# Half-sparse attention's threshold search and the experts' inner layer: who adds the marks, and in which number format

### What does this kernel compute?

```python
def _L0_attn_ref(x, W_qkv, b_qkv, W_out, b_out):
    qkv = x @ W_qkv + b_qkv
    q, k, v = qkv[..., :64], qkv[..., 64:128], qkv[..., 128:]
    scores = jnp.einsum('bqd,bkd->bqk', q, k) / jnp.sqrt(jnp.float32(64))
    topk = int(0.5 * scores.shape[-1])
    thr = jax.lax.top_k(scores, topk)[0][..., -1:]
    sparse_mask = (scores >= thr).astype(scores.dtype)
    attn = jax.nn.softmax(scores * sparse_mask, axis=-1)
    return jnp.einsum('bqk,bkd->bqd', attn, v) @ W_out + b_out

def _L1_ffn_ref(x, gate_w, gate_b, w1, b1, w2, b2, gamma, beta):
    gate_logits = x @ gate_w + gate_b
    topk_vals, topk_idx = jax.lax.top_k(gate_logits, 2)
    topk_w = jax.nn.softmax(topk_vals, axis=-1)
    h = jax.nn.relu(jnp.einsum('bsh,ehf->bsef', x, w1) + b1)
    expert_out = jnp.einsum('bsef,efh->bseh', h, w2) + b2
    ...  # weighted sum of the two chosen, residual, layer norm
```

### Which lines change?

In the attention stage VectorE now only writes 0/1 marks (bf16) for tiles 0 to 4 in all 26 rounds. TensorE adds the eight strips of 132 columns of a tile's marks in PSUM by eight products with a unit matrix, and VectorE reduces the 132 columns that are left, for two groups of tiles (0 to 2, and 3 with 4), with the candidates of each group worked out apart. ScalarE counts tiles 5 to 8 in all rounds. The program of TensorE goes by rounds, scores and transposes have one PSUM buffer instead of two, and the product with the values is turned: two strips of 64 partitions that are copied out and joined by one more product. In the experts' stage the hidden layer is one fp32 product on 64 rows, the lower half of the array for even experts and the upper for odd ones, and the splitting is replaced by one copy.

```diff
 ROUNDS = 26
 PIECE = 352
-COUPLES = ((2, 0), (3, 1))
-LONE = 4
-HANDED_AT = 12
-FIELD = 2048.0
-ROUNDER = 1.5 * 2.0 ** 34
+GROUPS = ((0, 1, 2), (3, 4))
+MARKED = 5
+ACT_GROUPS = ((5, 6), (7, 8))
+WIDE = SEQ // 8
 SLACK = 2.0 ** -13
-def act_tiles(r):
-    return ((5, 6), (7, 8)) if r < HANDED_AT else ((LONE, 5, 6), (7, 8))
...
-        both = k.sb("both", [128, 2])
-        ps_s = k.ps("ps_s", [128, 2, 3, 512])
-        ps_m = k.ps("ps_m", [128, 2, 512])
+        ot = k.sb("ot", [128, 128])
+        ps_s = k.ps("ps_s", [128, 3, 512])
+        ps_m = k.ps("ps_m", [128, 3, 512])
+        ps_n = k.ps("ps_n", [128, 2, 512])
...
+        def scores(pe, t):
+            n = height(t)
+            if t == 0:
+                pe.wait_ge(s_kt, 1)
+            else:
+                pe.wait_ge(s_sk, t)
             for c in range(3):
...
+                last = pe.matmul(ps_s[0:n, c, 0:PIECE], qt[:, 128 * t:128 * t + n],
+                                 kt[:, PIECE * c:PIECE * (c + 1)], start=True, stop=True)
+            last.then_inc(s_s, 1)
...
         def mix(pe, of, t):
             n = height(t)
             pe.wait_ge(s_ptk, t + 1)
-            if t >= 2:
-                pe.wait_ge(s_y, t - 1)
+            if t >= 1:
+                pe.wait_ge(s_ok, t)
             for c in range(NT):
-                m = height(c)
-                last = pe.matmul(ps_m[0:n, t % 2, 0:C], pt[0:m, t % 2, c, 0:n], v[0:m, of, c], start=c == 0, stop=c == NT - 1)
+                m, strip = height(c), slice(C * (c % 2), C * (c % 2) + C)
+                last = pe.matmul(ps_m[strip, 0, 0:n], v[0:m, of, c], pt[0:m, t % 2, c, 0:n], start=c < 2, stop=c >= NT - 2)
+                if c == NT - 2:
+                    last.then_inc(s_o2, 1)
             last.then_inc(s_o, 1)
+        def keep_outputs(act, t):
+            n = height(t)
+            act.wait_ge(s_o, t + 1)
+            act.wait_ge(s_o2, t + 1)
+            if t >= 1:
+                act.wait_ge(s_b, t)
+            act.activation(ot[:, 0:n], ps_m[:, 0, 0:n], ACT.Copy).then_inc(s_ok, 1)
+        def turn_back(pe, t):
+            n = height(t)
+            pe.wait_ge(s_ok, t + 1)
+            if t >= 1:
+                pe.wait_ge(s_y, t)
+            pe.matmul(ps_m[0:n, 1, 0:C], ot[:, 0:n], both[:], start=True, stop=True).then_inc(s_b, 1)
...
-        def count_pairs(dve, of, r):
...
-        def count_lone(dve, of):
...
-        def halve(dve, chain, of, r):
...
+        NORM_AT = NT
+        TURN_AT = NORM_AT + 2
+        QUERIES_AT = TURN_AT + 1
+        KEYS_AT = QUERIES_AT + 1
+        SCORES_AT = KEYS_AT + 1
+        RESIDUAL_AT = 16
+        def mark(dve, of, t):
+            dve.tensor_scalar(marks[:, t], s[:, of, t], cand[:, of, t:t + 1], None, ALU.is_ge).then_inc(s_mk, 1)
+        def add_marks(pe, r, t):
+            g = 0 if t in GROUPS[0] else 1
+            pe.wait_ge(s_mk, MARKED * r + t + 1)
+            at = WIDE * (t - GROUPS[g][0])
+            for c in range(8):
+                last = pe.matmul(ps_n[:, g, at:at + WIDE], eyeb[:], marks[:, t, WIDE * c:WIDE * (c + 1)], start=c == 0, stop=c == 7)
+            if t == GROUPS[g][-1]:
+                last.then_inc(s_n[g], 1)
+        def members(g):
+            return slice(GROUPS[g][0], GROUPS[g][-1] + 1)
+        def count(dve, of, r, g):
+            dve.wait_ge(s_n[g], r + 1)
+            k_ = len(GROUPS[g])
+            dve.tensor_reduce(cnt[:, of, members(g)], ps_n[:, g, 0:WIDE * k_].rearrange("p (t n) -> p t n", t=k_), axis=AX, op=ALU.add).then_inc(s_cnt[g], 1)
+        def find_hits(dve, of, r, g):
+            a = members(g)
+            dve.wait_ge(s_cnt[g], r + 1)
+            dve.scalar_tensor_tensor(hit[:, of, a], cnt[:, of, a], float(KEEP), rng[:, of, a], ALU.is_ge, ALU.mult).then_inc(s_hit[g], 1)
+        def raise_low(dve, of, r, g):
+            a = members(g)
+            dve.wait_ge(s_hit[g], r + 1)
+            dve.scalar_tensor_tensor(low[:, of, a], hit[:, of, a], 0.5 ** (r + 1), low[:, of, a], ALU.mult, ALU.add).then_inc(s_low[g], 1)
+        def next_candidate(dve, of, r, g):
+            a = members(g)
+            dve.wait_ge(s_low[g], r + 1)
+            dve.scalar_tensor_tensor(cand[:, of, a], rng[:, of, a], 0.5 ** (r + 2), low[:, of, a], ALU.mult, ALU.add).then_inc(s_cand[g], 1)
+            dve.wait_ge(s_cand[g], r + 1)
         def search(b, of, before, more):
...
-                    if before:
-                        tail_products(pe, to)
-                    if more:
-                        head_products(pe, before)
+                    for r in range(ROUNDS):
+                        for t in GROUPS[0]:
+                            add_marks(pe, r, t)
+                        if before and 1 <= r < NT + 1:
+                            transpose_probabilities(pe, to, r - 1)
+                        if more:
...
+                            elif SCORES_AT <= r < SCORES_AT + NT:
+                                scores(pe, r - SCORES_AT)
+                        for t in GROUPS[1]:
+                            add_marks(pe, r, t)
+                        if before:
+                            if 3 <= r < NT + 3:
+                                turn_back(pe, r - 3)
+                            if 2 <= r < NT + 2:
+                                mix(pe, to, r - 2)
+                        if more:
+                            if r == QUERIES_AT:
+                                if before:
+                                    pe.wait_ge(s_ok, NT)
+                                values(pe)
+                            elif r == SCORES_AT:
+                                sums(pe)
                 @block.vector
                 def _(dve):
                     chain = Chain(dve, s_chain)
                     for r in range(ROUNDS):
-                        count_pairs(dve, of, r)
-                        if r < HANDED_AT:
-                            count_lone(dve, of)
-                        halve(dve, chain, of, r)
+                        last = r + 1 == ROUNDS
+                        mark(dve, of, 0)
+                        if more and SCORES_AT + 1 <= r < SCORES_AT + 1 + NT:
+                            keep_scores(dve, to, r - SCORES_AT - 1)
+                        if r:
+                            count(dve, of, r - 1, 1)
+                            find_hits(dve, of, r - 1, 1)
+                        mark(dve, of, 1)
+                        if r:
+                            raise_low(dve, of, r - 1, 1)
+                        mark(dve, of, 2)
+                        if r:
+                            next_candidate(dve, of, r - 1, 1)
                         if before:
                             if r < NT:
                                 mask(dve, to, r)
-                            if 3 <= r < NT + 3:
-                                finish(dve, chain, to, r - 3)
+                            if 4 <= r < NT + 4:
+                                finish(dve, chain, to, r - 4)
                         if more:
-                            if r == HEAD_AT:
-                                norm(dve, chain)
-                            elif r == HEAD_AT + 1:
+                            if r == NORM_AT:
+                                minus_mean(dve, chain)
+                            elif r == NORM_AT + 1:
+                                normalise(dve, chain)
+                            elif r == QUERIES_AT:
                                 keep_turned(dve)
-                            elif HEAD_AT + 3 <= r < HEAD_AT + 3 + NT:
-                                keep_scores(dve, chain, to, r - HEAD_AT - 3)
-                    if more:
-                        intervals(dve, chain, to)
+                            elif r == SCORES_AT + NT + 1:
+                                intervals(dve, chain, to)
+                        mark(dve, of, 3)
+                        count(dve, of, r, 0)
+                        find_hits(dve, of, r, 0)
+                        mark(dve, of, 4)
+                        raise_low(dve, of, r, 0)
+                        if not last:
+                            next_candidate(dve, of, r, 0)
+                    count(dve, of, ROUNDS - 1, 1)
+                    find_hits(dve, of, ROUNDS - 1, 1)
+                    raise_low(dve, of, ROUNDS - 1, 1)
...
-                        for g, tiles in enumerate(act_tiles(r)):
+                        for g, tiles in enumerate(ACT_GROUPS):
...
-                            pool.wait_ge(s_ca[g], 2 * (r + 1) + (max(0, r + 1 - HANDED_AT) if g == 0 else 0))
+                            pool.tensor_scalar(base[:, a], rng[:, of, a], 0.5 ** (r + 2), None, ALU.mult).then_inc(s_pchain, 1)
+                            pool.wait_ge(s_ca[g], 2 * (r + 1))
                             pool.tensor_scalar(hit[:, of, a], cnt[:, of, a], 0.0, 0.5 ** (r + 1), ALU.is_le, ALU.mult).then_inc(s_up[g], 1)
...
-                        for g, tiles in enumerate(act_tiles(r)):
```

(108 more changed lines are left out.)

158 lines of the change are left out of this document (62 added, 96 removed).

### What did one profiled run look like?

The page is one execution under the profiler, slowest core; times in us unless marked ns, Lnnn a source line. Parts: engine busy times, 40 slices in busy tenths (PEclk is TensorE's granted clock), DMA queues, the critical chain, the costliest instruction groups (busy, mean ns, idle before and its releaser), DMA issues. The chain is left out here.

```text
span 12483.8 us, 168627 instructions
## 1 busy us (share of the span) xinstructions
PE 8379.2 (67%) x55994; PEld 5067.6 (41%) x55994; DVE 8858.6 (71%) x16942; ACT 6520.9 (52%) x11464; POOL 4515.6 (36%) x7575
## 2 busy tenths in 40 slices
PE   4656554444544445366999999975557889886887
PEld 4545442333433333233444444435453444443333
DVE  5767644988998989745666666646666888886665
ACT  0101012888888888711555555551116888885444
POOL 6777721656666556442000000001111222222333
PEclk8878765555555555555999999995558999998888
DMA  3333310000000000033221121211101111112433
GB/s 89 97 96 96 97 29 6 2 4 3 3 3 3 4 3 3 12 89 66 38 38 37 36 38 38 38 32 34 34 25 42 45 44 42 47 42 50 79 74 75
DMA packets 510831, 509.71 MB, mean 41 GB/s; under 512 B 340081, under 2 KB 402199, under 8 KB 507623
## 3 DMA queue, kind: packets, MB, share of 16 engines
q1 hardware_dynamic: 460743, 365.85, 13.3%
q0 software_dynamic: 49312, 134.45, 3.7%
HBM read 347.07 MB, written 83.80 MB: 35 GB/s over the span
## 5 line engine op out<-in xcount | busy, mean ns | idle before, releaser
L1259 ACT ACTIVATE cs_junk_a<-cs_s,cs_cand 128x1056 bf16<-128x1056 f32 (+1 forms) x1888 | 2190.9, 1161 | 304.6 <-POOL cs_cand L1243 227.4
L1965 ACT ACTIVATE ds_pt<-ds_ps 128x512 f32<-128x512 f32 (+2 forms) x2624 | 1418.9, 567 | 1080.9 <-PE ds_ps L1884 698.9
L1754 DVE TENSOR_REDUCE ds_mx<-ds_ps 128x2 f32<-128x1024 f32 (+3 forms) x1536 | 1423.0, 955 | 653.8 <-PE ds_ps L1723 478.4
L2782 DVE TENSOR_SCALAR_CACHE_REDUCE es_sc<-es_ps_s,es_tmin 128x1024 f32<-128x1024 f32 (+1 forms) x1152 | 1415.3, 1276 | 102.7 <-PE es_ps_s L2878 102.0
L2749 ACT ACTIVATE es_ex<-es_sc,es_nmax 128x1056 bf16<-128x1056 f32 (+1 forms) x1152 | 1344.1, 1170 | 194.2 <-DVE es_sc L2782 188.5
L362 POOL DMA_INDIRECT as_g<-in_fmap,as_idx x1024 | 1203.9, 1176 | 435.6 <-issue 308.7
L2878 PE MATMUL es_ps_s<-es_qt,es_kt 64*128 64x512 f32 (+1 forms) x4608 | 1227.2, 632 | 47.1 <-DVE es_sc L2782 32.0
L1880 PE MATMUL ds_ps<-ds_q,ds_ky 99*128 99x512 bf16 (+4 forms) x5376 | 1024.8, 269 | 150.0 <-issue 100.6
L1158 DVE SCALAR_TENSOR_TENSOR cs_junk_p<-cs_s,cs_cand,cs_marks 128x1056 f32<-128x1056 f32 x832 | 1061.1, 1312 | 0.0
L1076 PE MATMUL cs_ps_s<-cs_eye,cs_s 128*128 128x128 f32 (+1 forms) x1296 | 290.1, 404 | 951.6 <-ACT cs_s L1067 951.6
L1720 PE MATMUL ds_ps<-ds_ky,ds_q 96*128 96x512 bf16 (+3 forms) x3072 | 846.8, 338 | 91.3 <-DVE ds_mx L1754 40.0
(11 more groups left out here) (500 smaller groups left out, 18204.0 us busy)
## 6 DMA issues: line engine op xcount, KB each, us to landing
fs_gb_all<-gates_t SPq DMA_DIRECT2D x96, 704.0 KB, 10.5
ds_q<-qk SPq DMA_DIRECT2D x384, 132.0 KB, 3.5
es_qt<-es_qt SPq DMA_DIRECT2D x128, 264.0 KB
es_kt<-es_kt SPq DMA_DIRECT2D x128, 264.0 KB
attended<-ds_ot SPq DMA_DIRECT2D x256, 70.1 KB
hs_ot<-attended SPq DMA_DIRECT2D x64, 280.5 KB
as_gq<-in_a_qfeat SPq DMA_DIRECT2D x16, 1024.0 KB
as_g<-in_fmap,as_idx POOLq DMA_INDIRECT x1024, 2.8
```

The source lines that it names most:

```text
L1259: act.activation(junk_a[0:n, t - LONE], s[0:n, of, t], ACT.Sign, bias=cand[0:n, of, t:t + 1], scale=-1.0, accum_out=cnt[0:n, of, t:t + 1]) ...
L1754: dve.reduce_max(mx[:, t, c, 2 * pair:2 * pair + 2], ps1[:, u % 2, :, 0:wide], axis=AX).then_inc(s_p1k, 1)
L1965: act.activation(pt[0:m, u % NP, 0:wide], ps2[0:m, u % 2, 0:wide], ACT.Exp).then_inc(s_e, 1)
L2782: dve.tensor_scalar(sc[0:n, hh, t, 0:LAST], ps_s[0:n, u % NP].rearrange("p a n -> p (a n)"), -0.125, tmin[0:n, hh, t:t + 1], ALU.mult, ALU ...
```

### How fast was the old version?

| what | value |
|---|---|
| time, median of 3 | 12492.77 us (12488.69 to 12497.65) |
| the profiled execution: its own time, its span | 12485.84 us, 12483.8 us |
| busy share of the span: PE, DVE, ACT, POOL | 67%, 71%, 52%, 36% |
| granted TensorE clock, mean over the span | 0.757 |

### Faster or slower?

Run time went down by 1.6%.

| | before | after |
|---|---|---|
| time, median | 12493.54 us (12488.69 to 12497.65, 4 runs) | 12284.98 us (12283.79 to 12291.86, 4 runs) |
| ratio to before | 1 | 0.9835 (0.9821 to 0.9849) |
| span of the profiled execution | 12483.8 us | 12283.4 us |
| busy PE, DVE, ACT, POOL | 67%, 71%, 52%, 36% | 75%, 70%, 51%, 34% |
| granted TensorE clock, mean | 0.757 | 0.833 |

A forecast was written before the change was run, and what follows sets the result against it. VectorE was taken to bound the attention blocks and back-to-back TensorE the experts' stage. From 12493 us, 160 us (10 a block) and 90 us (experts) came off, giving 12243, predicted as 12240 us, range 12060 to 12430.

The forecast's parts named there:

- VectorE's new round takes 5.4 us: Attention stage: five marks 3.4 us, reductions about 0.8, six small steps 1.2; 140 us for 26 rounds.
- ScalarE falls off the end of the block: Attention stage: ScalarE's four tiles, 4.7 us a round, no longer end after VectorE; before, some 6 us after it.
- The clock rises: Attention stage: denser TensorE work was expected to raise its clock from half much of the time.
- The strongest way to slower: TensorE's clock stays at half: about 25 us more a block, near 12800 us; slower by over 0.2% had chance 0.10.
- A block takes about 180 us if nothing waits: Attention stage: 140 us of rounds, 36 us of other VectorE work and the barrier; about 195 us before.
- 4 to 5 us of waits come on top: Attention stage: allowance of 4 to 5 us a block for waits, leaving a gain of 10 us a block.
- The same gain for all sixteen blocks, nothing at the edges: Attention stage: 10 us gained in each of sixteen blocks, 160 us in all, with no term for the edges.
- Experts: 90 us forecast: Experts' stage: 65 us from 384 cheaper pairs plus perhaps 25 us from splitting saved on VectorE.
- 65 us to cheaper pairs of experts: Experts' stage: overlapping products on two halves leave 0.17 us gained for each of 384 pairs, 65 us.
- 25 us to the splitting: Experts' stage: the splitting saved on VectorE adds perhaps 25 us of gain.
- the 0.73 us that were scaled from products of 512 columns: Experts' stage: an overlapped pair of 352-column products takes about 0.73 us, from 1.07 us for 512 columns.
- this ring: Experts' stage: the ScalarE ring on two PSUM buffers gives half back, leaving 0.17 us a pair.

### Why was the prediction right, and where its steps missed?

The forecast was 12240 us (12060 to 12430), 253 us less than before. Measured were 12285 us, 209 us less. Direction and range held; the parts of the sum held less well, and in two places errors cancelled, which was luck.

**The main cause.** Of the 200 us between the profiled spans, 129 us come from the attention stage and 89 us from the experts' stage; the unchanged stages between them gave 22 us back. In the attention stage the length of a block of 26 rounds is set by VectorE, and marks summed by TensorE make VectorE's round of five tiles shorter, 5.3 us instead of 6.3. With the same five tiles on VectorE but counted the old way a block took 202.3 us, with the changed stage 185.8 us. The kernel before stood at 194.3 us, as it gave one tile to ScalarE from round 12 on. So half of the 16.5 us went into taking that tile back, and ScalarE, which had ended last, is now idle for 27 us at the end of a block. In the experts' stage the whole gain is VectorE's splitting of fp32 numbers into bf16 parts: with the three bf16 passes kept and the splitting left out the stage took 990.6 us, the same as the 990.5 us with the new fp32 products.

**VectorE's new round takes 5.4 us: right.** It was summed from five marks, reductions in PSUM and six small steps. Rounds with nothing else in them take 5.3 us, and 6.5 us with a mask (7.5 before). The parts were off both ways: the two reductions take 0.99 us of work and not 0.8, and the small steps less than the 1.2 us given them.

**ScalarE falls off the end of the block: right.** VectorE's wait at the edge fell from 8.2 to 2.9 us a block.

**The clock rises: right.** The strongest way to slower was that it stays at half (about 12800 us). It went from 0.56 to 0.87 in the stage, while the many small products filled TensorE from 48% to 76% of the time; with seven eighths of these products left out it was 0.60. The Trainium skill, in "TensorE: Matmul & The Clock Gate", Part 1, tells that the default clock is the halved one and that activity releases it; that agrees with this stage, where 0.56 is near the 1.2 GHz level and 0.87 is mostly 2.4 GHz.

**A block takes about 180 us if nothing waits, and 4 to 5 us of waits come on top: both mis-sized, and the two nearly cancelled.** VectorE waited 10.6 us a block for sums and 0.7 us for scores, 11.3 us in all. TensorE works in program order, and the sums stand behind the transposes and scores of a tile, which take 1.2 and 2.0 us. With seven eighths of the marks' products left out the clock fell to 0.60, both waits together were still 8.0 us, and a block took 182.3 us. Without these waits the block is 174.5 us and not 180: the 26 rounds take 138 us and not 140, VectorE's other work 34 us and not 36, and the 180 had been rounded up. So the block came out at 185.8 us against the forecast 184 to 185, and the gain at 8.5 us against 10.

**The same gain for all sixteen blocks, nothing at the edges: wrong.** The middle fourteen gave 119 us and the first one 14. The last one gave 33, as ScalarE had ended 25 us behind VectorE there; VectorE's first row behind it, before, had been idle for that long:

```profile
5219.45 11.14 DVE L1062 SCALAR_TENSOR_TENSOR cs_s<-cs_s,cs_low 128x1056 f32<-128x1056 f32 x9 [25.16 <-PEq L54]
```

The part ahead of the first block grew by 18 us (54.0 to 71.9) and the tail behind the last by 19 us (38.2 to 57.0). Scores and transposes now have one PSUM buffer instead of two, so that outside the search they alternate with their reader; these are score copies ahead of the first block, before and after:

```profile
2123.86 1.26 DVE L993 TENSOR_SCALAR_CACHE_REDUCE cs_s<-cs_ps_s 128x1056 f32<-128x1056 f32 x1 [0.51 <-PE cs_ps_s L1053]
...
2125.63 1.26 DVE L993 TENSOR_SCALAR_CACHE_REDUCE cs_s<-cs_ps_s 128x1056 f32<-128x1056 f32 x1 [0.51 <-PE cs_ps_s L1053]
```

```profile
2126.67 1.26 DVE L1011 TENSOR_SCALAR_CACHE_REDUCE cs_s<-cs_ps_s 128x1056 f32<-128x1056 f32 x1 [2.14 <-PE cs_ps_s L1070]
...
2130.08 1.26 DVE L1011 TENSOR_SCALAR_CACHE_REDUCE cs_s<-cs_ps_s 128x1056 f32<-128x1056 f32 x1 [2.13 <-PE cs_ps_s L1070]
```

A tile goes from 1.8 to 3.4 us, nine times, which is 15 of the 18 us. Both edges are read from the traces only; no run gave the second buffer back. The forecast had a term for neither.

**Experts: 90 us forecast, 89 us measured, for the wrong reason, so the closeness is luck.** The prediction gave 65 us to cheaper pairs of experts and 25 us to the splitting. The pairs gave nothing. The two halves do overlap (two products of 352 columns in 0.92 us where both may start, though not in the 0.73 us that were scaled from products of 512 columns), but in every second pair the product of the odd expert waits for ScalarE to empty one of two PSUM buffers, and the average is 1.77 us against 1.74 us before. The prediction had seen this ring and let it take back half; it took back all. With a third buffer the pairs went to 1.55 us and a chunk with nothing else in it from 15.0 to 13.6 us, but the stage only from 990.5 to 966.6 us, since the chunks with other work in them did not follow. The splitting, 2.8 us of VectorE's work for each chunk in front of products that wait for it, was worth all 89 us instead of 25.

**The unchanged stages had no term in the sum, and 22 us were missed there.** Nearly all of it lies in one unchanged stage, which took 1925.6 us between its first and last score copies instead of 1903.2. At six of its loop's jumps back to the start VectorE waited 11.0 to 11.9 us for the first scores, where it had waited 8.0 to 8.5. One of them, before, and then after with TensorE's rows ahead of it:

```profile
9818.30 1.28 DVE L2782 TENSOR_SCALAR_CACHE_REDUCE es_sc<-es_ps_s,es_tmin 128x1024 f32<-128x1024 f32 x1 [7.99 <-PE es_ps_s L2878]
```

```profile
9685.96 1.54 PE L2669 MATMUL es_ps_p<-es_xt,es_w_qk 64*128 64x352 f32 x2 [10.16 <-issue]
...
9689.56 0.95 PE L2669 MATMUL es_ps_p<-es_xt,es_w_qk 64*128 64x352 f32 x1 [2.05 <-issue]
...
9692.84 1.28 DVE L2877 TENSOR_SCALAR_CACHE_REDUCE es_sc<-es_ps_s,es_tmin 128x1024 f32<-128x1024 f32 x1 [11.91 <-PE es_ps_s L2973]
```

After the jump TensorE stops once more behind its first two instructions, with no wait that the profile shows; before, it went on at once. With the experts' part alone the stage took 1907.9 us, and with both parts but only an eighth of the marks' products on TensorE 1907.5 us; in all four traces with both the new counting and all of these products it took 1925 to 1929 us. This would fit the size or the place of TensorE's program, but no run tried either, and the cause stays open.

### What carries over to other kernels?

Where several engines share a loop, first find which one ends last and by how much: a cheaper way of counting is worth only what it takes off that engine, and what is moved at the same time can use up the gain, as 8 of 16.5 us a block were here. Look for the work that a new number format makes unnecessary on other engines before costing the products themselves; and before counting on overlapping products, walk the ring through the PSUM buffers and their reader for two or three steps. A PSUM buffer taken away inside a loop is also gone in the part ahead of it and behind it, where nothing hides its wait.

### What did the runs show of the hardware?

TensorE's granted clock is not a matter of being busy alone. In the experts' stage with both fp32 products of a pair on the lower 64 rows, TensorE was busy 98% of a stretch of 500 us and was granted 0.51, near the level of 1.2 GHz; outer products took 1.44 us that take 0.81 us at the full clock. With the two products on the two halves it was busy 83% of the stage and was granted 0.88. The Trainium skill, "TensorE: Matmul & The Clock Gate", Part 1, says that the gate is set by how busy the array has been; this run shows 98% busy at the low level, so here the measurement decides. It is one run, and in 48 us of it the same products ran at a granted clock of 1.00, busy all the time as well, so the lower half does not by itself keep the clock down. The full clock came behind six small products on all 128 rows and went behind 18 small ones on 64 rows; what decides is not shown.

The use of both halves was worth 768 us in the kernel, far more than the overlap that was expected of it (105 us): a chunk of eight pairs with nothing else in it took 15.0 us with the overlap, 18.2 us without it at the full clock, and 34.2 us without it at the low one.

Small products can be a help to the products around them: with 660 instead of 5280 columns of marks a round the attention stage's clock went from 0.87 to 0.60, a product of the scores from 517 to 744 ns on average, and VectorE's wait for the scores from 0.7 to 4.0 us a block.
